# Spline attention: the order and the pieces of VectorE's passes, a minimum of the negated sum, and the place of four turned chunks

## The diff under test

- VectorE's list for a group: the gate is cut in two halves of 392 elements, and each stands between passes of which the later reads what the earlier wrote. The clip of a group is cut in three pieces (392, 196 and 196 elements) that stand behind the line pass and behind each left pass.
- The gate of a group comes at the start of the next group's list; it stood at the end of the list before.
- The last addition of a group writes the negated sum and its minimum; the block's minimum is then the negated maximum directly, where there were a maximum and a negation. ScalarE's exponential has a scale of -1.
- TensorE turns chunks 2, 4 and 6 right behind the next group's scores, where they stood at the end of the group's list.

```diff
--- before.py
+++ after.py
@@ -1485,8 +1485,7 @@
         s1 = [sb(f"s1{g}", [P, QUART]) for g in range(4)]
         s2 = [sb(f"s2{g}", [P, QUART]) for g in range(4)]
         inner = [sb(f"inner{g}", [P, QUART]) for g in range(2)]
-        gmax = [sb(f"gmax{r}", [P, 4]) for r in range(2)]
-        rmax = [sb(f"rmax{r}", [P, 1]) for r in range(2)]
+        gmin = [sb(f"gmin{r}", [P, 4]) for r in range(2)]
         nmax = [sb(f"nmax{r}", [P, 1]) for r in range(2)]
         rinv = sb("rinv", [P, 1])
         by_query = sb("by_query", [P, VW])
@@ -1503,9 +1502,9 @@
         part = lambda r, g: prob[r][:, QUART * g:QUART * (g + 1)]
 
         (loaded, q_ready, inverted, heads_folded, o_ready, y_made, x_added, out_stored, margin_set, s_made, clipped, v_ready, s_ready, cubed, line_made, inner_made, tanh_made, with_tanh, based, left_added,
-         right_made, right_gated, all_added, max_found, max_ready, exp_done, turned, copied, weighed, placed, waits_met_v, waits_met_p) = (
+         right_made, right_gated, all_added, max_ready, exp_done, turned, copied, weighed, placed, waits_met_v, waits_met_p) = (
             sem(n) for n in ("loaded", "q_ready", "inverted", "heads_folded", "o_ready", "y_made", "x_added", "out_stored", "margin_set", "s_made", "clipped", "v_ready", "s_ready", "cubed", "line_made", "inner_made",
-                             "tanh_made", "with_tanh", "based", "left_added", "right_made", "right_gated", "all_added", "max_found",
+                             "tanh_made", "with_tanh", "based", "left_added", "right_made", "right_gated", "all_added",
                              "max_ready", "exp_done", "turned", "copied", "weighed", "placed", "waits_met_v", "waits_met_p"))
 
         with nc.Block() as block:
@@ -1606,7 +1605,7 @@
                 def right_side(g):
                     def stage(eng, t, r, p):
                         n = 4 * t + g
-                        eng.wait_ge(right_gated, n + 1)
+                        eng.wait_ge(right_gated, 2 * n + 2)
                         if g == 0:
                             eng.wait_ge(x_added, t + 1)
                         for i, cubes in enumerate((s1, s2)):
@@ -1641,7 +1640,7 @@
                 def project_out(eng, t, r, p):
                     eng.wait_ge(o_ready, t + 4)
                     eng.wait_ge(x_added, t + 4)
-                    eng.wait_ge(right_gated, 4 * t + 16 if not isinstance(t, int) else min(4 * t + 16, 4 * BLOCKS3 + 1))
+                    eng.wait_ge(right_gated, 8 * t + 32 if not isinstance(t, int) else min(8 * t + 32, 8 * BLOCKS3 + 2))
                     rows = slice(VW * (p % 2), VW * (p % 2 + 1))
                     for f in range(HALVES):
                         mm = eng.matmul(yp[:, f, :], m.WT[rows, W_O3 + f, :], o[rows, :], start=True, stop=True)
@@ -1660,25 +1659,30 @@
                 pe.sem_inc(right_made, 4)
                 pe.sem_inc(turned, 14)
                 pe.sem_inc(weighed, 2)
-                pipeline_pairs(pe, [(scores(0), 0), (right_side(2), 1), (weigh(5), 3), (weigh(6), 3), (turn(0), 2),
-                                      (scores(1), 0), (project_out, 4), (right_side(3), 1), (turn(1), 2), (weigh(0), 2), (turn(2), 2),
-                                      (fold_heads, 3), (scores(2), 0), (right_side(0), 0), (weigh(1), 2), (turn(3), 2), (weigh(2), 2), (turn(4), 2),
-                                      (scores(3), 0), (right_side(1), 0), (weigh(3), 2), (turn(5), 2), (weigh(4), 2), (turn(6), 2)])
+                pipeline_pairs(pe, [(scores(0), 0), (turn(6), 3), (right_side(2), 1), (weigh(5), 3), (weigh(6), 3), (turn(0), 2),
+                                      (scores(1), 0), (project_out, 4), (right_side(3), 1), (turn(1), 2), (weigh(0), 2),
+                                      (fold_heads, 3), (scores(2), 0), (turn(2), 2), (right_side(0), 0), (weigh(1), 2), (turn(3), 2), (weigh(2), 2),
+                                      (scores(3), 0), (turn(4), 2), (right_side(1), 0), (weigh(3), 2), (turn(5), 2), (weigh(4), 2)])
 
             @block.vector
             def _(dve):
-                def gate(g):
+                def gate(g, j):
                     def stage(eng, t, r, p):
+                        at = slice(SUB * j, SUB * (j + 1))
                         eng.wait_ge(right_made, 4 * t + g + 5)
                         eng.wait_ge(turned, 7 * t + min(2 * g + 2, 7))
-                        eng.scalar_tensor_tensor(banked(part(r, g)), banked(x[g][:, :]), 0.0, U, ALU.is_gt, ALU.mult).then_inc(right_gated, 1)
+                        eng.scalar_tensor_tensor(part(r, g)[:, at], x[g][:, at], 0.0, up[:, j, 0:SUB], ALU.is_gt, ALU.mult).then_inc(right_gated, 1)
                     return stage
 
                 def clip(g, j):
                     def stage(eng, t, r, p):
                         if j == 0:
                             eng.wait_ge(s_made, 4 * t + g + 9)
-                        eng.tensor_scalar(x[g][:, SUB * j:SUB * (j + 1)], scp[:, j, 0:SUB], 6.0, -6.0, ALU.min, ALU.max).then_inc(clipped, 1)
+                        first, end = ((0, SUB), (SUB, SUB + SUB // 2), (SUB + SUB // 2, 2 * SUB))[j]
+                        bank = first // SUB
+                        ins = eng.tensor_scalar(x[g][:, first:end], scp[:, bank, first - SUB * bank:end - SUB * bank], 6.0, -6.0, ALU.min, ALU.max)
+                        if j != 1:
+                            ins.then_inc(clipped, 1)
                     return stage
 
                 def add_tanh(g):
@@ -1713,12 +1717,12 @@
                 def add_right(g):
                     def stage(eng, t, r, p):
                         n = 4 * t + g
-                        eng.wait_ge(right_gated, n + 2)
+                        eng.wait_ge(right_gated, 2 * n + 4)
                         eng.wait_ge(left_added, 2 * n + 10)
                         f = banked(part(r, g))
                         eng.sem_inc(waits_met_v, 1)
-                        eng.tensor_tensor_reduce(out=f, in0=F, in1=f, scale=1.0, scalar=-3.0e38, op0=ALU.add, op1=ALU.max,
-                                                 accum_out=gmax[r][:, g:g + 1]).then_inc(all_added, 1)
+                        eng.tensor_tensor_reduce(out=f, in0=F, in1=f, scale=-1.0, scalar=3.0e38, op0=ALU.add, op1=ALU.min,
+                                                 accum_out=gmin[r][:, g:g + 1]).then_inc(all_added, 1)
                     return stage
 
                 def add_output(eng, t, r, p):
@@ -1730,27 +1734,23 @@
                     eng.wait_ge(weighed, 7 * t + 9)
                     eng.reciprocal(rinv[:, :], op[:, VW:V1]).then_inc(inverted, 1)
 
-                def row_max(eng, t, r, p):
+                def negated_max(eng, t, r, p):
                     eng.wait_ge(all_added, 4 * t + 5)
-                    eng.tensor_reduce(rmax[r][:, :], gmax[r][:, :], AX.X, ALU.max).then_inc(max_found, 1)
-
-                def negated_max(eng, t, r, p):
-                    eng.wait_ge(max_found, t + 1)
                     eng.wait_ge(exp_done, 4 * t + 4)
-                    eng.tensor_scalar(nmax[r][:, :], rmax[r][:, :], -1.0, None, ALU.mult).then_inc(max_ready, 1)
+                    eng.tensor_reduce(nmax[r][:, :], gmin[r][:, :], AX.X, ALU.min).then_inc(max_ready, 1)
 
                 dve.sem_inc(clipped, 2)
                 dve.sem_inc(with_tanh, 3)
                 dve.sem_inc(left_added, 8)
-                dve.sem_inc(right_gated, 1)
+                dve.sem_inc(right_gated, 2)
                 dve.sem_inc(all_added, 1)
                 dve.sem_inc(x_added, 4)
                 order = []
                 for g in range(4):
-                    (g2, l2), (g3, l3) = (((g - back) % 4, int(g < back)) for back in (2, 3))
-                    between = {1: ([(invert, 3)], []), 2: ([], [(add_output, 4)]), 3: ([(row_max, 1)], [(negated_max, 1)])}.get(g, ([], []))
-                    order += [(add_tanh(g3), l3)] + between[0] + [(times_x(g3), l3)] + between[1] + [(left(g3, 0), l3), (clip(g, 0), 0), (left(g3, 1), l3),
-                              (clip(g, 1), 0), (add_right(g3), l3), (gate(g2), l2)]
+                    g3, l3 = (g - 3) % 4, int(g < 3)
+                    small = {1: [(invert, 3)], 2: [(add_output, 4)], 3: [(negated_max, 1)]}.get(g, [])
+                    order += [(gate(g3, 0), l3)] + small + [(add_tanh(g3), l3), (gate(g3, 1), l3), (times_x(g3), l3), (clip(g, 0), 0), (left(g3, 0), l3),
+                              (clip(g, 1), 0), (left(g3, 1), l3), (clip(g, 2), 0), (add_right(g3), l3)]
                 pipeline_pairs(dve, order)
 
             @block.scalar
@@ -1813,7 +1813,7 @@
                 def exponent(g):
                     def stage(eng, t, r, p):
                         eng.wait_ge(max_ready, t + 1)
-                        eng.activation(part(r, g), part(r, g), ACT.Exp, bias=nmax[r][:, :]).then_inc(exp_done, 1)
+                        eng.activation(part(r, g), part(r, g), ACT.Exp, scale=-1.0, bias=nmax[r][:, :]).then_inc(exp_done, 1)
```

## The computation

```python
q = proj(Wq).transpose(0, 1, 3, 2); k = proj(Wk); v = proj(Wv).transpose(0, 1, 3, 2)   # 4 heads of 32, N = 3136
sim = jnp.einsum('bhnd,bhdm->bhnm', q, k) / math.sqrt(dh)
xs = jnp.clip(sim, -6.0, 6.0)
kan = base_w[0, 0] * jax.nn.silu(xs) + jnp.einsum('...k,k->...', b_splines(xs), coef)  # cubic, 8 coefficients
attn = jax.nn.softmax(kan, axis=-1)
out = jnp.einsum('bhnm,bhmd->bhnd', attn, v)
return jnp.einsum('bihw,ci->bchw', out.transpose(0, 1, 3, 2).reshape(B, h * dh, H, W), Wo)
```

## Baseline

| | before |
|---|---|
| median time | 7359.09 us (7358.36 to 7369.08, 3 runs) |
| profiled execution: time, span | 7375.66 us, 7373.8 us |
| granted TensorE clock, mean | 0.972 of full speed; 1.00 from 2000 to 7300 us |
| busy in the span | PE 87%, DVE 84%, ACT 78%, POOL 73% |
| busy from 4000 to 5000 us | PE 889.9, DVE 988.2, ACT 946.9, POOL 947.2 us |
| VectorE, start of one gate to the next | 6.83 us (4021.50 to 4028.33) |
| small operations of VectorE, mean | reciprocal 155 ns, maximum 148 ns, negation 149 ns, output addition 277 ns |
| idle of ScalarE before tanh, 4000 to 5000 us | 42.0 us in 147 groups, ended mostly by VectorE's clip |
| idle of TensorE before the scores, same stretch | 45.1 us, ended mostly by VectorE's tanh pass |

### Profiler output for the unedited kernel

One profiled execution on the slowest core, in us unless ns is written; L12 is line 12 of the kernel. 1 busy time (PEld: TensorE's weight loads), 2 busy tenths in 40 slices (PEclk: granted clock), 3 DMA queues, 4 the chain that ended last, 5 costly groups with the idle time before them and its releaser, 6 DMA issues. The chain is left out here.

```text
span 7373.8 us, 137613 instructions
## 1 busy us (share of the span) xinstructions
PE 6436.5 (87%) x38830; PEld 4303.3 (58%) x38830; DVE 6212.3 (84%) x9509; ACT 5723.2 (78%) x9040; POOL 5404.4 (73%) x3378
## 2 busy tenths in 40 slices
PE   6777889999688888888888888888888888888888
PEld 4655547677355555555555555555555555555556
DVE  4334664444499999999999999999999999999998
ACT  4445113233399999999999999999999999999997
POOL 3324000000399999999999999999999999999997
PEclk7888999999799999999999999999999999999998
DMA  2000000000100000000000000000000000000000
GB/s 72 22 18 27 1 0 0 0 0 0 63 11 1 1 1 1 1 1 11 1 1 1 1 1 1 11 19 1 1 1 1 1 2 2 4 4 4 4 4 6
DMA packets 76428, 56.25 MB, mean 8 GB/s; under 512 B 51032, under 2 KB 73976, under 8 KB 75512
## 3 DMA queue, kind: packets, MB, share of 16 engines
q1 hardware_dynamic: 72992, 54.02, 2.6%
q10 hardware_dynamic: 3288, 0.33, 0.0%
HBM read 37.87 MB, written 16.44 MB: 7 GB/s over the span
## 5 line engine op out<-in xcount | busy, mean ns | idle before, releaser
L1579 POOL TENSOR_TENSOR a_s<-a_s,a_v 128x784 f32<-128x784 f32 x1568 | 2914.3, 1859 | 301.8 <-ACT a_s L1789 290.7
L1615 PE MATMUL a_right_sides<-a_s,diag_d 128*128 128x392 f32 x6272 | 2282.7, 507 | 16.0 <-POOL a_s L1579 1.0
L1615 PEld LDWEIGHTS a_right_sides<-a_s,diag_d 128*128 128x128 f32 x6272 | 1131.5, 190 | 1061.4 <-POOL a_s L1579 344.0
L1710 DVE SCALAR_TENSOR_TENSOR a_kan<-a_s,spline_c,a_kan 128x784 f32<-128x784 f32 x1568 | 1620.2, 1033 | 50.7 <-issue 0.3
L1572 POOL TENSOR_TENSOR a_inner<-a_inner,a_x 128x784 f32<-128x784 f32 x784 | 1460.9, 1863 | 0.0
L1789 ACT ACTIVATE a_s<-a_v 128x784 f32<-128x784 f32 x1568 | 1335.2, 852 | 4.7
L1637 PEld LDWEIGHTS a_weighed<-a_V,a_probT 128*128 128x128 f32 x9800 | 1242.2, 193 | 162.2
L1780 ACT ACTIVATE a_v<-a_a 128x784 f32<-128x784 f32 x1568 | 1335.1, 852 | 0.3
L1637 PE MATMUL a_weighed<-a_V,a_probT 128*128 128x65 f32 x9800 | 1232.8, 270 | 0.0
L1627 PE MATMUL a_turned<-ident,a_prob 128*128 128x128 f32 x4900 | 798.2, 281 | 322.3 <-ACT a_probT L1797 320.8
L1602 PE MATMUL a_scores<-a_K,a_q 32*64 32x392 f32 x6272 | 699.6, 515 | 276.5 <-DVE a_kan L1692 245.2
(11 more groups left out here) (198 smaller groups left out, 5811.0 us busy)
## 6 DMA issues: line engine op xcount, KB each, us to landing
rows<-bias_rows_dram SPq DMA_DIRECT2D x112, 91.0 KB
X<-in_x_dram SPq DMA_DIRECT2D x4, 1568.0 KB, 13.7
a_q<-q_dram SPq DMA_DIRECT2D x392, 16.0 KB, 2.0
mask<-in_window_mask_dram SPq DMA_DIRECT2D x56, 98.0 KB
a_V<-v_dram SPq DMA_DIRECT2D x4, 812.5 KB, 8.6
q_dram<-Q SPq DMA_DIRECT2D x14, 224.0 KB, 1.9
k_dram<-K SPq DMA_DIRECT2D x14, 224.0 KB, 1.9
a_K<-k_dram SPq DMA_DIRECT2D x8, 392.0 KB, 5.1
```

Of the source, the lines that this page charges most:

```text
L1579: eng.tensor_tensor(s, s, v, ALU.mult).then_inc(cubed, 1)
L1615: mm = eng.matmul(up[:, j, 0:SUB], steps[i][:, :], cubes[g][:, SUB * j:SUB * (j + 1)], start=(i == 0), stop=(i == 1))
L1710: eng.scalar_tensor_tensor(F, banked((s1, s2)[j][g][:, :]), c[:, 3 + j:4 + j], F, ALU.mult, ALU.add).then_inc(left_added, 1)
```

## Forecast, written ahead of the run

VectorE, 99% busy, was taken to bound 784 groups of 6.83 us; 0.33 - 0.14 - 0.11 = 0.08, taken as 0.07 us a group, gave about 55 us, less a few for waits: 7311 us, range 7290 to 7355.

## On the chip

Change in run time: -0.14%.

| | before | after |
|---|---|---|
| median time | 7362.14 us (7358.36 to 7369.08, 20 runs) | 7351.75 us (7336.51 to 7386.48, 20 runs) |
| ratio | | 0.9986, 95% interval 0.998 to 0.9993 |
| profiled execution: time, span | 7375.66, 7373.8 us | 7350.43, 7348.6 us |
| mean time of a block of four groups | 27.32 us | 27.25 us |
| a block in which nothing is disturbed | 27.31 us | 27.03 us |

(A block's time is the distance from the start of one block's last addition to that of the next one's, over the 195 distances of a trace.

A forecast was written before the change was run, and what follows sets the result against it.

The forecast's parts named there:

- The sum for VectorE: Spline attention, VectorE's start-to-start times: net 0.08 us saved a group, taken as 0.07, times 784 groups, about 55 us.
- 0.33 us a group is saved: VectorE's dependent passes: 0.20 us from a clip piece behind the line pass, 0.13 us from half a gate behind tanh.
- 0.14 us for more pieces: VectorE's cut passes: each further piece adds about 0.07 us, two of them 0.14 us a group.
- 0.11 us for small operations no longer hidden: VectorE's small operations, beside an independent gate, are now paid: about 0.13 + 0.20 + 0.13 us in four groups.
- close too late: Loop through the scores: a wait of 0.15 us a group would give about 7420 us; slower had chance 0.10.
- have 0.3 us or more to spare in a group: In the spline attention, TensorE and ScalarE were said to have at least 0.3 us spare in each group.
- a few microseconds taken off for new waits: Allowance for new waits of VectorE: a few us off the gain of about 55 us.

The follow-up runs named there:

- the two experiments on the pace: One more 206-element VectorE addition in each block: in the changed kernel 7456.23 us; in the kernel before with TensorE's new list 7750.23 us.

## Afterwards

### Why the prediction was wrong

**The main cause.** The change gave VectorE all that was forecast, and TensorE's clock took most of it back. An undisturbed block of four groups fell from 27.31 to 27.03 us, 0.28 us in each of 196 blocks, 55 us. But in 35 places of the profiled execution TensorE ran at half its clock for 3.41 us, none of which the kernel before had; such a block took mostly 28.15 us, 1.12 us more, about 40 us together. Shown by experiment: with four matmuls of no use put ahead of the first weighing of a block, which shorten the idle piece of TensorE that the change had gathered from 1.26 to 0.36 us, undisturbed blocks still took 27.03 us, there was no such stretch up to the last blocks, and the kernel took 7305.54 us, against 7351.75 us for the change as made and 7362.14 us before. The mean granted clock says the same of the other executions: 0.944 to 0.970 in the 20 of the changed kernel, 0.977 to 0.978 in the 4 with the added matmuls, 0.972 to 0.977 in 19 of the kernel before.

**The sum for VectorE was right.** It said that 0.33 us a group is saved by independent passes between dependent ones, and that 0.14 us for more pieces and 0.11 us for small operations no longer hidden go off, which leaves 0.07 to 0.08 us. Measured: 6.83 us a group became 6.76 us (27.03 / 4). The line pass reached its dependent follower after 1.15 us and now reaches an independent one after 0.94 us; a half of the gate costs 0.47 us where the full gate cost 0.89; a quarter piece of the clip costs 0.27 us. The small operations cost 0.20 us (reciprocal), 0.20 (output addition) and 0.07 (the block's minimum), 0.47 us a block; 0.13, 0.20 and 0.13 were put down for them.

**The scores did not close too late.** That was named as the strongest way to lose. The clip started 2.36 us after the tanh pass (2.37 was computed), the scores had ended 1.98 us after it, and VectorE did not wait.

**The step that failed** is the sentence that TensorE and ScalarE "have 0.3 us or more to spare in a group", with only a few microseconds taken off for new waits. The spare time is there, but it was treated as harmless, and its distribution was not looked at. Before, TensorE's idle time in the group with the fold (the matmul with the matrix fold_heads, ahead of the third group's scores) was cut up by a turned chunk that waited for ScalarE's copy of the chunk before it. TensorE's timeline before shows 0.77 us idle ahead of the chunk and none ahead of the fold:

```profile
4028.05 1.00 PE L1637 MATMUL a_weighed<-a_V,a_probT 128*128 128x65 f32 x8
4029.83 0.66 PE L1627 MATMUL a_turned<-ident,a_prob 128*128 128x128 f32 x4 [0.77 <-ACT a_probT L1797]
4030.41 0.33 PE L1655 MATMUL a_scores<-fold_heads,a_by_query 128*64 128x64 f32 x2
4030.67 0.89 PE L1602 MATMUL a_scores<-a_K,a_q 32*64 32x392 f32 x8
```

The change puts that chunk behind the scores, and the idle time stands in one piece of 1.26 us ahead of the fold. All 35 stretches of half the clock begin 1.0 to 1.3 us behind the start of a fold, while the sum had taken every duration of TensorE at the full clock. The right sides then took 4.25 us instead of 2.80 and VectorE waited 1.04 us for them. The stated range, 7290 to 7355 us, holds the measured time, but not for its reason: no cost of the clock is in it, and the forecast gain of 51 us was five times that measured.

**Two conditions are needed together: the gathered idle piece and a pace of the blocks away from 27.31 us.** With blocks of 27.03 us and the idle piece there were 35 stretches of half the clock (low stretches); with blocks of 27.03 us and the added matmuls in the idle piece, none up to the last blocks. With TensorE's new list alone, blocks of 27.30 us and an idle piece of 1.25 us, there was no low stretch and the time did not change (ratio 0.9998). With TensorE's new list, VectorE's old one and, in the second and fourth pair, a block slowed to 27.60 us by one more addition, a low stretch came with every seventh block, at the same place. With TensorE's old list and VectorE's new one there was none with blocks of 27.2 to 27.8 us.

Since the idle piece stands in every block, and the falls came at even distances, I take it that a fall needs the thin stretch around the fold (TensorE busy for 2.24 of 3.50 us) to come at a certain moment, and that the pace of the blocks decides how often it does. This is argued from the distances, not shown by a run of its own. In the changed kernel a fall came every 109.2 us for long stretches, three blocks of 27.03 us and one of 28.15, which is 27.31 us a block on average, the pace of before. But a fall does not bring the blocks back to that pace in general: in the kernel slowed to 27.60 us the falls lay 194.6 us apart, 27.79 us a block. Open too is why some stretches of the changed kernel, up to 540 us long, had no fall.

The Trainium skill, page "TensorE: Matmul & The Clock Gate", section "A second HAM failure mode: psum-queue depth-cycling", tells of a kernel in which frequent short idles between groups of matmuls make the clock go back and forth. The trace of the changed kernel agrees: the clock fell 35 times and came back each time, and the longest idle piece of the thin stretch was 1.26 us.

**Neither half of the change pays alone.** TensorE's part alone gave nothing (7365.21 us against 7366.98 for the kernel before beside it). VectorE's part alone took 7398.15 us, slower than before (ratio 1.0044). In its trace turned chunks at the end of their groups wait up to 0.96 us for ScalarE's copy of the chunk before and put off scores that VectorE, now quicker, needs sooner: a clip starts 1.18 us after the line pass instead of 0.94. Its median block was 27.48 us. With only chunk 2 left ahead of the fold the clock fell once, but this wait cost 0.24 us a block, and the kernel took 7349.5 us, as much as with the falls. Of the orders run, the turned chunks behind the scores serve VectorE best, if the idle time that this opens is filled.

### What to carry to other kernels

When a change makes the leading engine quicker or moves work of TensorE about, look at where TensorE's idle time then stands, not only at how much there is: an idle piece of 1.26 us in a thin stretch cost about three quarters (40 of 55 us in the blocks) of a gain that was otherwise as computed. Read the clock in windows of a few microseconds, since a mean of 0.98 over 1000 us was the whole loss here. A cheap test is to put matmuls without use into the idle piece: if the stretches of half the clock go and the kernel gets faster by doing more, it was the clock.

### What the runs showed of the hardware that was not expected

- One fall of the clock costs less than what TensorE loses, and still reaches the end: 1.45 us more for the right sides (4.25 against 2.80 us) became 1.12 us more for the block, as VectorE had little slack of its own (busy for 988.2 of 1000 us before).
- An addition of 206 elements on VectorE, with both inputs and the output in SBUF, took 0.37 or 2.10 us in the kernel with TensorE's new list and this addition, and 0.43 or 0.80 us in the changed kernel with it. Timelines of VectorE and GpSimd in the first of the two:

```profile
2502.68 2.10 DVE L1727 TENSOR_TENSOR a_pad<-WT 128x206 f32<-128x206 f32 x1
```

```profile
2501.72 1.02 POOL L1566 TENSOR_SCALAR a_inner<-a_x,spline_c 128x784 f32<-128x784 f32 x1
2502.68 1.86 POOL L1580 TENSOR_TENSOR a_s<-a_s,a_v 128x784 f32<-128x784 f32 x1
```

  Both start at 2502.68 us, and VectorE's small addition ends at 2504.78 us, 0.24 us behind GpSimd's product (2504.54). In the pairs where it took 0.37 us it stood beside the same product, a few hundredths of a microsecond earlier (in one block 4356.09 against 4356.18 us), and the product took 1.99 instead of 1.86 us. In the changed kernel with the addition it started while GpSimd's operation ahead of the product was at work, and ended 0.25 us behind the start of the product whether it took 0.43 or 0.80 us. The Trainium skill, page "GPSIMD Engine Reference", section "1. Specifications", says that the two engines share SBUF interfaces and that VectorE's instructions with two SBUF inputs contend for them; these durations agree. The changing length of this addition blurred the two experiments on the pace.
